# Attention: every second tile's sum of absolute score differences from pairwise maxima of copied scores

### Which function is being tuned?

```python
scores = jnp.einsum('bhqd,bhkd->bhqk', q, k) / math.sqrt(hd)
...
entropy = -jnp.sum(jnp.exp(logp) * logp, axis=-1, keepdims=True)
...
mean_score = scores.mean(axis=-1, keepdims=True)
...
smoothness = -jnp.abs(scores[..., 1:] - scores[..., :-1]).mean(axis=-1, keepdims=True)
harmony_smooth = jax.nn.sigmoid(harmony_gate) * (smoothness * 0.1)
scores = scores - truth_penalty + balance_adjustment + order_bonus + justice_adjustment + harmony_smooth
attn = jax.nn.softmax(scores, axis=-1)
```

### What does the change do?

With |a - b| = 2 max(a, b) - a - b, the sum of absolute differences of neighbours is 2 (sum of pairwise maxima) - 2 (sum of all scores) + first score + last score. For even tiles ScalarE copies the scores from PSUM into a buffer `S` behind the exponentials, and VectorE, behind the entropy product, takes the maxima of the scores and of the copy one column on, and their sum; the output of the maxima goes over `att_E`. The difference matmul and the absolute sum of even tiles are gone; those of odd tiles stay, all on ScalarE, with a scale of 0.5. The term of the sum and the two edge scores comes from a wider matmul of the mean (8 columns for 4) by way of `edge`, `meanw` and `stat`, and GpSimd adds it in `shift`. The score matmul of tile n waits for the maxima of tile n - 3 as well where that is even. `S` lies where one of the two buffers `power` (rounding of the FFN weights) was; the second of three roundings is issued at step 8 for 6.

```diff
-            def act_differs(n):
-
-                return n < LAG or n % 2 == 1
+            def by_product(n):
+
+
+
+                return n % 2 == 1
 
             def differed(eng, n):
 
-                on_act = sum(act_differs(j) for j in range(n))
-                if on_act:
-                    eng.wait_ge(ph["diff_act"], on_act)
-                if n > on_act:
-                    eng.wait_ge(ph["diff_dve"], n - on_act)
+                if n // 2:
+                    eng.wait_ge(ph["diff_act"], n // 2)
+                eng.wait_ge(ph["diff_dve"], (n + 1) // 2)
...
-                    "stat": ([P, GROUPS, 2, TT, HG], F32), "ksum": ([P, GROUPS], F32),
-                    "meanw": ([P, GROUPS, HG], F32), "w": ([P, 7, GT], F32), "r": ([P, GT], F32),
-                    "rh": ([GT, P], F32R), "rl": ([GT, P], F32R)}
+                    "stat": ([P, GROUPS, 3, TT, HG], F32), "ksum": ([P, GROUPS], F32), "edge": ([P, GROUPS, 3], F32),
+                    "meanw": ([P, GROUPS, 2, HG], F32), "w": ([P, 7, GT], F32), "r": ([P, GT], F32),
+                    "r_parts": ([HD + GT, P], F32R)}
...
-                power = att_tail[:, 2 * TT * P + 3 * 512:2 * TT * P + 5 * 512].rearrange("p (j n) -> p j n", j=2)
+                power = att_tail[:, 2 * TT * P + 3 * 512:2 * TT * P + 4 * 512]
+                ph["S"] = att_tail[:, 2 * TT * P + 4 * 512:2 * TT * P + 5 * 512]
...
-                            last = pe.matmul(to[:, GT + HG * t:GT + HG * (t + 1)], q32[:, t * P:(t + 1) * P],
-                                             ph["meanw"][:, g % GROUPS, :], start=True, stop=True)
+                            last = pe.matmul(to[:, GT + 2 * HG * t:GT + 2 * HG * (t + 1)], q32[:, t * P:(t + 1) * P],
+                                             ph["meanw"][:, g % GROUPS].rearrange("p m h -> p (m h)"),
+                                             start=True, stop=True)
...
                             pe.wait_ge(ph["ent"], n - 2)
+                            if not by_product(n - 3):
+                                pe.wait_ge(ph["diff_dve"], (n - 3) // 2 + 1)
...
-                        if i == 0:
+                        if i == 1:
                             stacked(pe, g, "d")
-                        if n >= 1:
-                            differed(pe, n)
+                        if n >= 3:
+                            pe.wait_ge(ph["diff_act"], n // 2)
...
-                        if n < NS:
+                        if n < NS and by_product(n):
...
+                                if not by_product(n):
+                                    act.wait_ge(ph["diff_dve"], n // 2)
                             act.activation(ph["E"][:, n % 2, :], score_bank(n)[:, :], ACT.Exp,
                                            bias=ring("nmax", n), accum_out=ring("Z", n))\
                                 .then_inc(ph["exped"], 1)
+                            if not by_product(n):
+                                if n >= 2:
+                                    act.wait_ge(ph["diff_dve"], n // 2)
+                                act.activation(ph["S"][:, :], score_bank(n)[:, :], ACT.Copy).then_inc(ph["copied"], 1)
...
-                        if 1 <= n <= NS and act_differs(n - 1):
-                            act.wait_ge(ph["diff"], n)
-                            act.activation(bank[DIFF][:, :], bank[DIFF][:, :], ACT.Abs,
+                        if 1 <= n <= NS and by_product(n - 1):
+                            act.wait_ge(ph["diff"], n // 2)
+
+                            act.activation(bank[DIFF][:, :], bank[DIFF][:, :], ACT.Abs, scale=0.5,
                                            accum_out=ring("Ab", n - 1)).then_inc(ph["diff_act"], 1)
...
-                        dve.tensor_scalar(ph["meanw"][:, g % GROUPS, :], gmask[:, :],
-                                          ph["ksum"][:, g % GROUPS:g % GROUPS + 1], 1 / SEQ,
+                        total = ph["ksum"][:, g % GROUPS:g % GROUPS + 1]
+                        edge = ph["edge"][:, g % GROUPS]
+                        dve.tensor_scalar(ph["meanw"][:, g % GROUPS, 0, :], gmask[:, :], total, 1 / SEQ,
+                                          ALU.mult, ALU.mult).then_inc(ph["mean_w"], 1)
+
+                        dve.scalar_tensor_tensor(out=edge[:, 0:2], in0=ph["k32"][:, 0::SEQ - 1], scalar=total,
+                                                 in1=ones32[:, 0:2], op0=ALU.subtract, op1=ALU.mult,
+                                                 accum_out=edge[:, 2:3]).then_inc(ph["edged"], 1)
+                        dve.wait_ge(ph["edged"], g + 1)
+                        dve.tensor_scalar(ph["meanw"][:, g % GROUPS, 1, :], gmask[:, :], edge[:, 2:3], 0.5,
...
-                        dve.tensor_copy(ph["stat"][:, g % GROUPS, 1], src[:, 1]).then_inc(ph["stat_read"], 1)
+                        dve.tensor_copy(ph["stat"][:, g % GROUPS, 1], sums[:, :, 0]).then_inc(ph["stat_read"], 1)
+                        dve.tensor_copy(ph["stat"][:, g % GROUPS, 2, 0::2], sums[:, 0::2, 1]).then_inc(ph["stat_read"], 1)
...
-                        if q >= 2:
-                            dve.wait_ge(ph["rounded"], q - 1)
-                        dve.tensor_scalar(power[:, q % 2].bitcast(I32), wq8[:, j].bitcast(I32), 0x7F800000, None,
+                        if q >= 1:
+                            dve.wait_ge(ph["rounded"], q)
+                        dve.tensor_scalar(power.bitcast(I32), wq8[:, j].bitcast(I32), 0x7F800000, None,
...
-                                      C_J: (3, 0.1), C_H: (4, -0.1 / (SEQ - 1))}.items():
+                                      C_J: (3, 0.1), C_H: (4, -0.2 / (SEQ - 1))}.items():
...
-                        if 1 <= n <= NS and not act_differs(n - 1):
-                            dve.wait_ge(ph["diff"], n)
-                            dve.tensor_reduce(ring("Ab", n - 1), bank[DIFF][:, :], AX, ALU.add,
-                                              apply_absolute_value=True).then_inc(ph["diff_dve"], 1)
                         if n < NS:
                             dve.wait_ge(ph["exped"], n + 1)
-
+                            if not by_product(n):
+                                dve.wait_ge(ph["copied"], n // 2 + 1)
                             dve.scalar_tensor_tensor(out=ph["E"][:, n % 2, :], in0=score_bank(n)[:, :],
                                                      scalar=ring("nmax", n), in1=ph["E"][:, n % 2, :],
                                                      op0=ALU.add, op1=ALU.mult, accum_out=ring("U", n))\
                                 .then_inc(ph["ent"], 1)
+                            if not by_product(n):
+                                dve.wait_ge(ph["ent"], n + 1)
+                                dve.scalar_tensor_tensor(out=ph["E"][:, n % 2, 1:], in0=score_bank(n)[:, 0:SEQ - 1],
+                                                         scalar=1.0, in1=ph["S"][:, 1:], op0=ALU.mult, op1=ALU.max,
+                                                         accum_out=ring("Ab", n)).then_inc(ph["diff_dve"], 1)
...
-                        if i in (4, 6, 12) and G < FT:
-                            exponents(G, (4, 6, 12).index(i))
+                        if i in (4, 8, 12) and G < FT:
+                            exponents(G, i // 4 - 1)
...
-                        scale(t, ph["Ab"][:, s], C_H)
+                        join(by_head(t), by_head(ph["Ab"][:, s]), ph["stat"][:, g % GROUPS, 2].rearrange("p t h -> p h t"),
+                             ALU.add)
+                        scale(t, t, C_H)
```

More of the change, by code:

```diff
@@ L235, in attention @@
                               "q_parts", "k_parts", "d_parts", "const_rows", "stk_qk0", "stk_qk1", "stk_d0", "stk_d1",
-                              "score", "maxed", "exped", "ent", "diff", "diff_act", "diff_dve", "prob_mm", "prob", "pv",
+                              "score", "maxed", "exped", "ent", "diff", "diff_act", "diff_dve", "copied", "edge", "prob_mm", "prob", "pv",
                               "scaled", "chain", "z_inv", "stat_read", "lns", "rz_ready", "shift", "shift_h", "shift_l",
@@ L247, in attention @@
                     "nmax": ([P, RING], F32), "Z": ([P, RING], F32), "U": ([P, RING], F32), "Ab": ([P, RING], F32),
-                    "stat": ([P, GROUPS, 2, TT, HG], F32), "ksum": ([P, GROUPS], F32),
-                    "meanw": ([P, GROUPS, HG], F32), "w": ([P, 7, GT], F32), "r": ([P, GT], F32),
-                    "rh": ([GT, P], F32R), "rl": ([GT, P], F32R)}
+                    "stat": ([P, GROUPS, 3, TT, HG], F32), "ksum": ([P, GROUPS], F32), "edge": ([P, GROUPS, 3], F32),
+                    "meanw": ([P, GROUPS, 2, HG], F32), "w": ([P, 7, GT], F32), "r": ([P, GT], F32),
+                    "r_parts": ([HD + GT, P], F32R)}
+            sems.remove("edge")
+            sems.append("edged")
             with phase("att", sems, bufs) as (ph, block):
                 OT = ph["OT"]
+                ph["rh"], ph["rl"] = ph["r_parts"][0:GT], ph["r_parts"][HD:HD + GT]
```

(35 more changed lines are left out.)

### What did one profiled run look like?

The page is one execution under the profiler, slowest core; times in us unless marked ns, Lnnn a source line. Parts: engine busy times, 40 slices in busy tenths (PEclk is TensorE's granted clock), DMA queues, the critical chain, the costliest instruction groups (busy, mean ns, idle before and its releaser), DMA issues. The chain is left out here.

```text
span 1554.2 us, 20486 instructions
## 1 busy us (share of the span) xinstructions
PE 1468.7 (94%) x6816; PEld 1016.4 (65%) x6816; DVE 1061.7 (68%) x2017; ACT 777.0 (50%) x1675; POOL 479.2 (31%) x517
## 2 busy tenths in 40 slices
PE   5799999999999999879999998999999979999997
PEld 3455545555555554368888886777777758888886
DVE  6878888888888888234554545788888864545444
ACT  2668888788888788512122123655555621121210
POOL 0566667666664320200110103433333310101010
PEclk9789999999999999989999998999999989999999
DMA  8877776676666550062000001000000023000000
GB/s 266 117 137 115 117 130 103 103 135 109 108 109 116 68 68 1 28 252 80 1 1 1 1 1 55 28 1 1 1 1 1 1 92 159 28 1 27 1 27 27
DMA packets 64407, 101.70 MB, mean 65 GB/s; under 512 B 5524, under 2 KB 26780, under 8 KB 64304
## 3 DMA queue, kind: packets, MB, share of 16 engines
q1 hardware_dynamic: 64304, 100.40, 31.4%
HBM read 48.59 MB, written 13.63 MB: 40 GB/s over the span
## 5 line engine op out<-in xcount | busy, mean ns | idle before, releaser
L1141 PE MATMUL bank<-ffn_nH,ffn_wf 128*128 128x512 f32 x768 | 301.7, 393 | 13.2 <-DMA ffn_wf<-ffn_q 13.2
L1141 PE MATMUL bank<-ffn_nL,ffn_wf 128*128 128x512 f32 x768 | 301.1, 392 | 0.0
L1200 ACT ACTIVATE ffn_h<-bank,col 128x512 f32<-128x512 f32 x96 | 66.3, 690 | 409.0 <-PE bank L1141 409.0
L1231 DVE SCALAR_TENSOR_TENSOR ffn_h<-bank,col,ffn_h 128x512 f32<-128x512 f32 x96 | 72.1, 751 | 272.8 <-PE bank L1141 272.8
L1088 POOL TENSOR_TENSOR X<-X,ffn_N 128x512 f32<-128x512 f32 x28 | 35.4, 1295 | 571.6 <-DVE ffn_N L1221 571.6
L716 ACT ACTIVATE att_PT<-bank,coef 128x512 f32<-128x512 f32 x256 | 174.9, 685 | 67.5 <-PE bank L477 66.4
L911 DVE SCALAR_TENSOR_TENSOR att_E<-bank,att_nmax,att_E 128x512 f32<-128x512 f32 x256 | 189.7, 741 | 4.3 <-ACT att_E L674 3.9
L674 ACT ACTIVATE att_E<-bank,att_nmax 128x512 f32<-128x512 f32 x256 | 175.5, 686 | 7.5 <-DVE att_nmax L799 7.3
L461 PE MATMUL bank<-att_Ds,att_Qs 96*128 96x512 f32 x256 | 171.3, 669 | 8.5 <-DVE att_Ab L906 3.4
L799 DVE TENSOR_REDUCE att_nmax<-bank 128x1 f32<-128x512 f32 x256 | 174.3, 681 | 2.2 <-PE bank L449 1.7
L1141 PEld LDWEIGHTS bank<-ffn_nH,ffn_wf 128*128 128x128 f32 x768 | 145.8, 190 | 44.3 <-DMA ffn_wf<-ffn_q 13.8
(11 more groups left out here) (175 smaller groups left out, 2854.3 us busy)
## 6 DMA issues: line engine op xcount, KB each, us to landing
ffn_wf<-ffn_q SPq DMA_DIRECT2D x24, 768.0 KB, 11.9
att_Ks<-att_tmp SPq DMA_DIRECT2D x48, 256.0 KB, 5.8
att_Qs<-att_tmp SPq DMA_DIRECT2D x48, 256.0 KB, 10.2
att_Ds<-att_tmp SPq DMA_DIRECT2D x48, 256.0 KB, 6.0
ffn_q<-wreg SPq DMA_DIRECT2D x36, 256.0 KB, 10.9
X<-x SPq DMA_DIRECT2D x8, 1024.0 KB, 5.4
out<-X SPq DMA_DIRECT2D x16, 256.0 KB, 2.0
wreg<-w_gate SPq DMA_DIRECT2D x12, 256.0 KB, 3.0
```

The costliest lines, as they stand in the source:

```text
L1141: mm = pe.matmul(bank[2 * j + i % 2][:, :], w[:, k, :], part[:, k, :], start=(k == 0 and part is ph["nH"]), stop=(k == KT - 1 and part is ...
```

### What were the times without the change?

| | |
|---|---|
| time, median of 3 runs | 1561.09 us (1558.85 to 1561.19) |
| time of the profiled execution, its span | 1556.06 us, 1554.2 us |
| busy over the span: PE, DVE, ACT, POOL | 94%, 68%, 50%, 31% |
| granted clock of TensorE, mean | 0.975 of full speed |
| entropy product (L911), 256 of them | 189.7 us, 741 ns each |
| difference matmul (L461), 256 of them | 171.3 us, 669 ns each |
| absolute sum on DVE (L906), 116 of them | 79.9 us, 689 ns each |
| absolute sum on ACT (L687), 140 of them | 81.5 us, 582 ns each |

### Faster or slower?

The kernel now needs 0.51% more time.

| | before | after |
|---|---|---|
| median | 1559.99 us (1555.85 to 1561.19, 6 runs) | 1567.50 us (1563.33 to 1571.00, 6 runs) |
| ratio | | 1.0051, 95% interval 1.0030 to 1.0071 |
| profiled execution, its span | 1556.06 us, 1554.2 us | 1563.33 us, 1561.6 us |
| busy: PE, DVE, ACT | 1468.7, 1061.7, 777.0 us | 1451.5, 1092.2, 827.6 us |

The kernel became slower by 0.5%. TensorE sheds 128 matmuls and 17.2 us of busy time, VectorE gains 30.5 us and ScalarE 50.6 us, and TensorE waits for both.

What follows compares the result with a forecast made beforehand. TensorE bounds the attention at 2.27 us a step; shedding 31 us leaves it 2.15, VectorE 2.06, ScalarE at most 2.16. Mutual losses make 2.20: 0.07 x 256 = 18 us off, 1561 - 18 = 1543 us, range 1526 to 1566.

Steps and rivals of the forecast that it cites:

- TensorE sets the pace: Attention: TensorE is the limiting engine, busy 98.88 of 100 us; VectorE at 86.72 and ScalarE at 82.43 follow it.
- TensorE sheds 0.24 us a matmul, 31 us in all: Attention: 128 removed difference matmuls at 0.24 us each save 31 us, 0.12 us a step, leaving TensorE needing 2.15.
- The loads of the other two: Attention: added work brings VectorE from about 1.96 to 2.06 us a step, ScalarE from 1.87 to 2.16 at most.
- Three engines so close lose something to each other: Attention: in-order engines within a few per cent lose time in heavy steps, giving 2.20 us a step, 18 us off.
- The first 24 tiles were counted like the others: Start of the attention: no separate term; the gain of 0.07 us a step was taken over all 256 steps.
- Nothing changes in the FFN and the mixer: FFN and mixer: no time gained or lost there.
- The strongest way to the other side: Attention: even-step chain maximum, exponentials, copy, entropy, maxima sets 2.31 us a step; 11 us later, 1572 us; slower: chance 0.20.
- priced at 741: Attention, VectorE: the added second scalar_tensor_tensor takes 741 ns, replacing a reduction of 689 ns.

### Why was the prediction wrong?

Forecast was a gain of 18 us, to 1543 us; the kernel became 0.5% slower, 1567.50 us for 1559.99, and outside the range of 1526 to 1566 us.

The main cause of the outcome: the matmuls taken away were worth only 14.8 us, and the work that took their place went to the two engines right behind TensorE, where it costs more than that. With these matmuls left out of the old kernel and nothing added, it gained 14.8 us (10 to 20 by the interval). The copy, added to the old kernel by itself, costs 12.3 us (9 to 15), which takes nearly all of it back. Ratios of single edits don't add up exactly, but -14.8 + 12.3 = -2.5, and the whole change is at +0.51% (8.0 us), so about 10 us are left.

Two runs on one chip give the same remainder. The changed kernel with the copy made for one tile only is at 0.9970 of the old one, the old kernel without the even difference matmuls at 0.9905: 10.1 us apart. In their profiled executions the first 24 tiles took 51.7 and 43.4 us, where the maxima are new to VectorE, and the 232 steps behind them 509.3 and 506.6 us. So most of the remainder lies at the start, as far as one execution of each can tell (this stage differed by 4.6 us between two kernels with the same code there). What of it is the maxima, the second wait ahead of the score bank's refill, the one buffer for the rounding of the FFN weights where there were two, or the setup, no run separates. Taking the maxima out of the changed kernel gives back 12.1 us, but that takes out their whole work, not only what they cost beyond the reductions.

Step by step:

- TensorE sets the pace, read from 98.88 busy us in 100. Right as a reading, but too little. VectorE at 86.72 and ScalarE at 82.43 were waiting for it before; that didn't mean that they would let it run faster. And the busy share isn't TensorE's room: without the even difference matmuls it still read 98.42, as the modelled probability matmul went from 404 to 529 ns.
- TensorE sheds 0.24 us a matmul, 31 us in all. This term failed first. What came back was 14.8 us for 116 of them, 0.13 us each, while TensorE's waits at weight loads, in 460 us, grew from 5.1 to 29.9 us for ScalarE's att_PT and from 0.9 to 7.6 us for the DMA of the stacked operands. The reading was off too: 0.24 us is the distance behind the probability matmul's weight load; behind that of the difference matmul it was 0.43 us in the same lines, by which 55 us would have come out. Neither distance is what the kernel gains.
- The loads of the other two: 2.06 us a step for VectorE and 2.16 us at most for ScalarE. Both hold: in 100 to 560 us of the changed kernel VectorE is busy 411.72 us and ScalarE 416.45 us for 202 tiles, 2.04 and 2.06 us a step.
- Three engines so close lose something to each other, which gives 2.20 us a step, down from 2.27. The direction of the mechanism was right, its size was not: counted in the same way it was 2.28 us a step (202 tiles in 460 us), 0.22 to 0.24 us above the mean work of either of the two. So the loss to each other, put at 0.04 us a step (2.20 against ScalarE's 2.16), took the whole gain. That heavy steps of one engine are not made good in its lighter ones, since each runs in order and only one or two tiles ahead, is argued and not shown. What is shown is that the waits move: with ScalarE's order alone changed, TensorE's wait for ScalarE's att_PT fell from 61.0 to 33.9 us, that for VectorE rose by more, and the pace over the 232 steps stayed at 2.255 us for 2.256.
- The first 24 tiles were counted like the others. There VectorE is busy 14.47 of 15 us while TensorE falls from 14.12 to 8.45; the stage took 50.8 us for 48.0. The four kernels without maxima had 43.4 to 48.0 us there, the four with maxima 50.8 to 54.9.
- Nothing changes in the FFN and the mixer: right, from the last exponentials to the end 934.5 us for 934.6.
- The strongest way to the other side was named with a chain through copy, entropy product and maxima, at 2.31 us a step and 1572 us (0.04 x 256 is 10 us and not 11, so 1571). The time came out on that side, within 5 us, and VectorE does wait 40.7 us for the copy in 460. But freeing the chain of it while ScalarE made a copy of that size elsewhere, behind its absolute value, gained nothing (1576.48 us). So the chain isn't all of it; how the copy's cost divides between its place and its load stays open.

That the serial use of a score bank can't be shortened by overlapping its readers is not tested here. The Trainium skill, "PSUM — Partial Sum Buffer" (PSUM bank collisions raise a hardware error), says that ScalarE and VectorE may not read one bank on the same partitions at once; no run here shows it, but by it the copy needs the bank to itself, ahead of, between or behind the other reads, as the kernel has it.

### What carries over to other kernels?

Price a removed instruction on a 99% busy engine by the room that the next engines have, not by its own pace: here the others were at 82 to 87% busy, and of the 0.24 us taken for a matmul 0.13 us came back. The cheap way to learn it is to leave the instruction out and add nothing. Where the replacement adds work to those engines, sum the work of all of them for a step and expect a handover loss between in-order engines with a lookahead of one or two tiles; here 0.2 us on 2.04 to 2.06. Test the largest wait of a trace by moving it before believing in it: if another one takes its place, that wait was not the cause by itself.

### What did the runs show of the hardware?

The maxima, a scalar_tensor_tensor of 128x511 with both inputs float32, one from PSUM and one from SBUF, take 691 ns against 745 ns for the entropy product of 128x512, though both are the same instruction with an accumulator; they had been priced at 741. Besides the one column, the scalar differs (a number for a column of the buffer), and no run separates what makes the 54 ns. A copy from PSUM to SBUF takes 598 ns, an absolute value within PSUM 595 (579 to 601 between the kernels), exponentials 690. The stage of the first 24 tiles differed between two kernels with the same code there by 4.6 us (48.0 and 43.4 us), at a mean granted clock of 0.71 and 0.78 from 52 to 100 us, so a difference of that size in it says little from one execution.
